# Regrouping the first loads of a convolution and scan kernel, folding the norm's affine step into its GELU, and splitting a group of keep-warm matmuls

## The chip, the cores and the metric

The kernel runs on the 8 cores of one Trainium2 chip (four cores on each of two dies). Each core computes one half of one of four images, with no traffic between cores. The metric is the device time of the slowest core in microseconds, as the median of the runs. The profile is of one execution and shows the slowest of its cores, core 4, unless another core is named.

## The reference, cut to what matters

Two blocks follow each other on x of shape (4, 32, 48, 48). Only the start of the first block is touched by the change:

```python
x = gelu(ln2d(conv1x1(inp, p1_w, p1_b), n1_g, n1_b))      # norm over the 32 channels of a pixel
x_cnn, attn_in = jnp.split(x, 2, axis=1)
x_cnn = gelu(dwconv3x3(x_cnn, dw_w, dw_b))                # 3x3, one filter per channel
...
qkv = dwconv3x3(conv1x1(x, qkv_w, qkv_b), qdw_w, qdw_b)   # on attn_in
q, k, v = jnp.split(qkv, 3, axis=1)                       # attention over channels, 8 heads
```

Behind it come the attention, a gated merge, a second norm and a gated product (the rest of block one), and then the second block: norm, a scan-like stage over the image in four orientations, and a small MLP.

## The kernel before, in words

The image is laid out on 128 partitions as 4 column phases times 32 channels (`Q4[r]` is the 32 rows of phase r), so that one partition holds every fourth column: 48 rows of 12 (`G`) pixels, 576 floats, treated as two halves of 288. The order of work is written out by hand: each engine has its own list of instructions (`block.sync`, `block.tensor`, `block.scalar`, `block.vector`, `block.gpsimd`) and waits on semaphores by name; nothing is reordered.

- **Loads (L278 to L282).** All are issued by SP, in this order: pack_a (194.5 KB), the halves of x (144 KB each, a semaphore each), pack_q (936 KB), pack_r, pack_d, pack_c. A pack is one DRAM array of 128 rows that holds many small weights side by side; `part(name)` is its slice of columns.
- **Head of TensorE's list (L312 to L346).** Six keep-warm matmuls on a zeroed tile (`keep_warm(n, b)`, L305: n matmuls of 128x128, each recorded as two instructions), a product that folds the centring into the first 1x1 convolution (L315, L316), one more keep-warm, the two halves of that convolution (L321), the two variances (L309), then, after `bias_ready`, three matmuls of 73 rows that put the padded-convolution bias of q, k and v into their banks (L328), twelve keep-warm matmuls (L329, counted on L305), and the first convolution (`convolve(CNN)`, L337), followed by those of q, k and v. Every convolution is 12 products, 3 row taps times 4 tiles of 32 output rows.
- **ScalarE (L648 to L661).** Table load, squares, logarithm and exponential of the variance, the GELU's table load (L652), the GELU of each half into `xb` (L655), and the moves of shifted phases into `xa` and `xb` (L659, L661).
- **VectorE (L805 to L825).** Zeroing, copy of the folded weight (L810), normalisation (L814) and its affine step with n1_g and n1_b (L817), copies of `xb` into `xa` (L821, L822), the zeroed right border (L824) and one shifted copy (L825). `xa` and `xb` are the image with a row of padding above and below, in two shifts of the phases, so that the three column taps of a 3x3 window lie on the rows that one product reads.
- **GpSimd (L1054 to L1071).** Zeroing, and, when pack_q has landed, bias_in times bias_dw (L1061, signals `bias_ready`) and the three products of the q, k and v weights (L1065, `qkv_ready`), later those of pack_d and pack_c (L1068 to L1071).

The bias product uses only the first `BIAS_ROWS` = 73 rows of its part of pack_q (8 tile halves times 9 taps, plus one).

Of the kernel before, what the change touches and what calls it, by code (L numbers as in the profile page):

```python
# [25 lines left out]
ALU = mybir.AluOpType  # L26
# [38 lines left out]
A_VECS = ["p1_b", "n1_g", "n1_b", "eps_a", "eps_b"]  # L65
# [12 lines left out]
PACKS = {"pack_a": PACK_A, "pack_q": PACK_Q, "pack_r": PACK_R, "pack_c": PACK_C, "pack_d": PACK_D}  # L78
# [16 lines left out]
def build(nc: bass.Bass, x, packs, out):  # L95
    ctx = ExitStack()
    with ctx:
# [8 lines left out]
        held = {n: sb(n + "_sb", [P, columns(pack)[1]]) for n, pack in PACKS.items()}  # L106
# [9 lines left out]
        xa, xb = sb("xa", [P, H + 2, G]), sb("xb", [P, H + 2, G])  # L116
# [44 lines left out]
        def rows_of(x4, c=None):  # L161

            return x4[:, 1:1 + H] if c is None else x4[:, 1 + HH * c:1 + HH * (c + 1)]
# [37 lines left out]
        def tokens_out(d):  # L201
# [25 lines left out]
        ZEROED = 7  # L227
        WARM = (6, 1, 12, 1, 4, 4)
# [3 lines left out]
        x_loaded = [sem(f"x_loaded{c}") for c in range(2)]  # L232
# [3 lines left out]
        (idle_ready, zeroed, xg_ready, moved, left_ready, right_zeroed, small_ready, w1g_ready, prep_ready, prep_taken,  # L236
         cen_ready, sq_ready, var_ready) = map(sem, [
            "idle_ready", "zeroed", "xg_ready", "moved", "left_ready", "right_zeroed", "small_ready", "w1g_ready",
            "prep_ready", "prep_taken", "cen_ready", "sq_ready", "var_ready"])
        (ln_done, rs_ready, unit_ready, tn_ready, xa_ready, xb_ready, bias_ready, qkv_ready, conv0_ready, cg_ready,  # L240
         squares_ready, ks_ready, qs_ready) = map(sem, [
            "ln_done", "rs_ready", "unit_ready", "tn_ready", "xa_ready", "xb_ready", "bias_ready", "qkv_ready", "conv0_ready",
# [33 lines left out]
        @block.sync  # L276
        def _(sp):
            sp.dma_start(held["pack_a"][:], packs["pack_a"]).then_inc(loaded["pack_a"], 16)  # L278
            for c in range(2):
                sp.dma_start(half(x_in, c), half(x, c)).then_inc(x_loaded[c], 16)  # L280
            for n in ("pack_q", "pack_r", "pack_d", "pack_c"):
                sp.dma_start(held[n][:], packs[n]).then_inc(loaded[n], 16)  # L282

            sp.wait_ge(zeroed, ZEROED)
            n = DIRS // 2 * XR * XP
            src, dst = (t[:].rearrange("p s d h w -> p s (d h w)").bitcast(F32) for t in (x1_parts, x2_parts))
            for i in range(2):
                sp.wait_ge(xl_ready, 2 * (i + 1))
                sp.dma_start(dst[P // 2:, :, n * i:n * (i + 1)], src[P // 2:, :, n * i:n * (i + 1)]).then_inc(x2_loaded[i], 16)  # L290

                last = n * (i + 1) - i
                sp.dma_start(dst[0:P // 2, :, n * i:last], src[0:P // 2, :, n * i + 1:last + 1]).then_inc(x2_loaded[i], 16)
            sp.wait_ge(fin_ready, 1)
            sp.dma_start(out, fin[:]).then_inc(stored, 16)
            sp.wait_ge(stored, 16)

        @block.tensor
        def _(pe):
# [30 lines left out]

            def convolve(g, taps=range(TAPS)):
                weights = w_cnn if g == CNN else w_qkv[:, g - 1]
                for k in taps:
                    for t in range(TILES):
                        a, c = divmod(t, 2)
                        last = mm(bank(CONV_BANK[g], HALF, slice(C * t, C * (t + 1))), weights[:, k, a],  # L337
                                  (xb if a else xa)[:, HH * c + k:HH * (c + 1) + k], start=(g == CNN and k == 0), stop=(k == TAPS - 1))
# [12 lines left out]
            mm(ps[:, TINY_BANK, 0:1], part("ci1"), pooled[:], start=True, stop=True).then_inc(ci1_in, 1)  # L351
            convolve(K)
            pe.wait_ge(ci_ready, 1)
            mm(ps[:, TINY_BANK, 1:2], part("ci2"), ci_hidden[:], start=True, stop=True).then_inc(ci2_in, 1)
            convolve(V, range(TAPS - 1))
# [23 lines left out]
            keep_warm(WARM[3], LATER_FREE_BANK)  # L379
# [47 lines left out]
            keep_warm(WARM[4], 7)  # L427
# [188 lines left out]
            keep_warm(WARM[5], 7)  # L616
# [14 lines left out]
        def _(act):  # L631
# [163 lines left out]
        def _(dve):  # L795
# [11 lines left out]
            v.memset(xa[P - C:P, 1:1 + H, 0:1], 0.0).then_inc(zeroed, 1)  # L807
# [4 lines left out]
            for c in range(2):  # L812
                dve.wait_ge(rs_ready, c + 1)
                v.scalar_tensor_tensor(out=half(tn, c), in0=bank(CEN_BANKS[c]), scalar=w_p1[:, P:P + 1], in1=half(rs, c),  # L814
                                       op0=ALU.add, op1=ALU.mult).then_inc(unit_ready, 1)
# [235 lines left out]
        def _(pool):  # L1051
# [43 lines left out]
def lay_out(v, turned):  # L1095

    packs = {n: np.zeros((P, columns(pack)[1]), np.float32) for n, pack in PACKS.items()}
# [46 lines left out]
    b_in = A("bias_in").reshape(P, 3, TILES, 2, CH)  # L1144
    b_dw = A("bias_dw").reshape(P, 3, TILES, 2, CH)
    valid = A("tap_valid").reshape(P, HH, G)
# [99 lines left out]
```

## Time and profile before

| | |
|---|---|
| time, median of 3 runs (lowest to highest) | 97.81 us (97.57 to 97.82) |
| span of the profiled execution, slowest core | 96.0 us (8 cores: 93.0 to 96.0) |
| TensorE busy | 83.8 us, 87% |
| VectorE, ScalarE, GpSimd busy | 49.5, 54.9, 19.6 us |
| moved by DMA | 5.45 MB |

The span runs from the first to the last instruction of a core.
### The profile page before, as it was taken

Reading aid. Unit: us, or ns where it says so; the run is one execution under the profiler, and the core shown is the slowest. Engines: PE = TensorE matmul, PEld = TensorE weight load, DVE = VectorE, ACT = ScalarE, POOL = GpSimd, SP = SyncE. Lnnn points to the kernel's source line nnn. Section 1 sums busy time; section 2 is a strip of 40 time slices with the busy share of each in tenths; the row PEclk is TensorE's granted clock in tenths of the full one; section 3 lists DMA queues with packets and bytes.
Section 4 is the critical chain, followed back from the end, with each engine's and each line's share of the span. In section 5 each row is a group of like instructions: output and inputs, shape, how many; then the busy total and the mean of one; then the engine's idle time right before and its main releaser. Section 6 shows DMA issues by size and latency. Waiting matters only on the chain.

```text
span 96.0 us, 1428 instructions; the slowest of 8 cores (93.0 to 96.0 us)
## 1 busy us (share of the span) xinstructions
PE 83.8 (87%) x540; PEld 56.9 (59%) x540; DVE 49.5 (52%) x122; ACT 54.9 (57%) x101; POOL 19.6 (20%) x24
## 2 busy tenths in 40 slices
PE   5948299999999997998799998999999989997670
PEld 5923179954566445645599965984975554345520
DVE  1000884003879525434990029890699999724210
ACT  5026951024684267659863287948498568573950
POOL 7300653800000091000000055005604800000000
PEclk9999955699999999999999999999999999999999
DMA  2899993000000000000007980000000000000001
GB/s 53 158 338 294 313 319 124 0 7 0 0 0 3 0 0 0 7 0 0 0 3 144 261 171 0 7 0 0 0 0 0 0 0 7 0 0 0 0 0 61
DMA packets 1734, 5.45 MB, mean 57 GB/s; under 512 B 192, under 2 KB 704, under 8 KB 1728
## 3 DMA queue, kind: packets, MB, share of 16 engines
q1 hardware_dynamic: 1728, 5.37, 20.4%
q8 instruction: 4, 0.07, 0.3%
q14 instruction: 2, 0.02, 0.0%
HBM read 3.84 MB, written 0.15 MB: 42 GB/s over the span
## 4 chain that ended last, share of the span: by engine, by line
PE 54%; DVE 17%; ACT 12%; DMA 9%; issue 4%; SPq 1%; POOL 1%; DVEq 0%
DMA pack_q_sb<-pack_q 9%; PE ps L337 7%; PE ps L305 5%; PE ps L579 4%; PE ps L328 3%; PE ps L466 3%; PE ps L500 3%; PE ps L471 3%; PE ps L467 3%; DVE bc_hi L967 2%; DVE bc_lo L969 2%; PE ps L439 2%; PE ps L388 2%; PE ps L627 2%; DVE yb L998 2%
## 5 line engine op out<-in xcount | busy, mean ns | idle before, releaser
L305 PE MATMUL ps<-idle 128*128 128x128 f32 x56 | 11.2, 370 | 1.0 <-DVE idle L805 1.0
L305 PEld LDWEIGHTS ps<-idle 128*128 128x128 f32 x56 | 10.6, 281 | 1.4 <-DVE idle L805 1.0
L1080 POOL TENSOR_TENSOR yb<-xc,zs 128x576 f32<-128x576 f32 (+1 forms) x4 | 5.9, 1480 | 26.9 <-ACT zs L728 26.9
L466 PE MATMUL ps<-x_parts,wc_hi 128*128 128x288 f32 (+1 forms) x24 | 7.3, 319 | 0.0
L467 PE MATMUL ps<-x_parts,wc_lo 128*128 128x288 f32 (+1 forms) x24 | 7.0, 306 | 0.0
L337 PE MATMUL ps<-xa,pack_q_sb 128*32 128x288 f32 x48 | 6.6, 410 | 0.0
L337 PE MATMUL ps<-xb,pack_q_sb 128*32 128x288 f32 x48 | 6.6, 410 | 0.0
L724 ACT ACTIVATE xc<-ps,pack_c_sb 128x576 f32<-128x576 f32 (+1 forms) x4 | 3.0, 762 | 4.6 <-PE ps L471 4.6
L500 PE MATMUL ps<-yb,pack_d_sb 128*128 128x288 f32 (+1 forms) x16 | 5.0, 436 | 0.4 <-DVE yb L998 0.4
L1073 POOL TENSOR_TENSOR wc_lo<-pack_d_sb,wc_hi 128x768 fp32r<-128x768 f32 x1 | 1.9, 1918 | 15.0 <-DVE wz_hi L900 15.0
L466 PEld LDWEIGHTS ps<-x_parts,wc_hi 128*128 128x128 f32 x24 | 4.5, 189 | 0.7 <-issue 0.7
L328 PE MATMUL ps<-pack_q_sb 73*128 73x288 f32 x6 | 3.0, 667 | 2.2 <-POOL pack_q_sb L1061 2.2
L309 PE MATMUL ps<-sq,pack_a_sb 128*128 128x288 f32 x12 | 4.0, 430 | 0.9 <-DVE sq L907 0.6
L471 PE MATMUL ps<-x_parts,wc_hi 128*128 128x288 f32 (+1 forms) x24 | 4.8, 307 | 0.0
L962 DVE COPY bs<-ps 64x312 f32<-64x312 f32 (+1 forms) x3 | 1.4, 470 | 6.5 <-PE ps L490 6.4
L496 PE MATMUL ps<-xc,w_dt 128*128 128x288 f32 (+1 forms) x16 | 4.7, 429 | 0.0
L467 PEld LDWEIGHTS ps<-x_parts,wc_lo 128*128 128x128 f32 x24 | 4.5, 190 | 0.0
L974 DVE TENSOR_SCALAR lg<-lg 128x576 f32<-128x576 f32 (+1 forms) x4 | 2.6, 662 | 3.2 <-ACT lg L732 3.2
L736 ACT ACTIVATE lg<-lg 128x576 f32<-128x576 f32 (+1 forms) x4 | 2.8, 702 | 2.5 <-DVE lg L974 2.5
L639 ACT ACTIVATE sq<-ps,w_p 128x288 f32<-128x288 f32 x2 | 1.0, 501 | 5.5 <-PE ps L321 5.5
L500 PEld LDWEIGHTS ps<-yb,pack_d_sb 128*128 128x128 f32 x16 | 2.8, 189 | 2.2 <-issue 0.9
L666 ACT ACTIVATE cg<-ps,pack_r_sb 128x288 f32<-128x288 f32 x1 | 0.5, 501 | 6.2 <-PE ps L337 6.2
(222 smaller groups left out, 203.4 us busy)
## 6 DMA issues: line engine op xcount, KB each, us to landing
x_parts<-x_parts SPq DMA_DIRECT2D x3, 338.0 KB, 4.8
pack_d_sb<-pack_d SPq DMA_DIRECT2D x1, 992.0 KB, 12.9
pack_r_sb<-pack_r SPq DMA_DIRECT2D x1, 966.5 KB, 10.6
pack_q_sb<-pack_q SPq DMA_DIRECT2D x1, 936.0 KB, 8.3
pack_c_sb<-pack_c SPq DMA_DIRECT2D x1, 373.5 KB, 13.3
x_parts<-x_parts SPq DMA_DIRECT2D x1, 337.5 KB, 6.0
x_in<-x SPq DMA_DIRECT2D x2, 144.0 KB, 4.2
pack_a_sb<-pack_a SPq DMA_DIRECT2D x1, 194.5 KB, 2.7
```

Of the source, the lines that this page charges most:

```text
L305: mm(ps[:, b, 0:P], idle[:], idle[:], start=True, stop=True)
L309: mm(bank(VAR_BANKS[c]), part("mean32"), half(sq, c), start=True, stop=True).then_inc(var_ready, 1)
L328: mm(bank(CONV_BANK[g]), w_bias[0:BIAS_ROWS, g - 1], part("tap_valid")[0:BIAS_ROWS], start=True, stop=False)
L337: last = mm(bank(CONV_BANK[g], HALF, slice(C * t, C * (t + 1))), weights[:, k, a], (xb if a else xa)[:, HH * c + k:HH * (c + 1) + k], star ...
L466: mm(here, wc_hi[:, kind, k], window(hi, kind, d, k), start=(k == 0), stop=False)
L467: mm(here, wc_lo[:, kind, k], window(hi, kind, d, k), start=False, stop=False)
L471: last = mm(here, wc_hi[:, kind, k], window(lo, kind, d, k), start=False, stop=(k == TAPS - 1))
L496: last = mm(bank(2 * sl + i, COLS[q // 2]), w_dt[:], xc[:, q, i, 0:COLS[q // 2]], start=True, stop=True)
L500: mm(bank(2 * sl + i, COLS[q // 2]), part("center64"), yb[:, q, i, 0:COLS[q // 2]], start=True, stop=True).then_inc(cenL_in, 1)
L579: last = mm(bank(b, HALF, slice(C * r, C * (r + 1))), weights[:, ph], src, start=True, stop=True)
L724: fn(tiles(xc, q), slot(sl, q), ACT.Silu, bias=part("conv_b")).then_inc(xc_ready, 1)
L1080: g.tensor_tensor(tiles(yb, q), tiles(xc, q), tiles(zs, q), ALU.mult).then_inc(xz_ready, 1)
```

## The change

- x is loaded as one transfer, first on SP's queue. pack_a shrinks to p1, center32 and p1_b and is issued by ScalarE, ahead of its first table load; behind it there comes pack_m (mean32 and the norm's vectors). pack_b, with bias_in, bias_dw and tap_valid, is loaded as 73 rows, second on SP's queue; pack_q keeps the rest. pack_r, pack_d and pack_c are as they were.
- GpSimd's bias product waits for pack_b, its q, k and v products for pack_q. TensorE's first variance waits for pack_m, its first convolution for pack_q, and the convolutions of q, k and v for one product each.
- The norm's affine step on VectorE is gone; the GELU has n1_g as its scale and n1_b as its bias.
- `xa` and `xb` get rows of 13 floats; the thirteenth column of phase 0 is zeroed at the start, so that the shifted copies are one move on ScalarE and three copies on VectorE in place of eight instructions.
- The twelve keep-warm matmuls become eight before the wait for `bias_ready` and six after the bias matmuls.

```diff
-PACK_A = [("p1", P), ("center32", P), ("mean32", P)] + [(v, 1) for v in A_VECS]
-PACK_Q = [("bias_in", 3 * P), ("bias_dw", 3 * P), ("tap_valid", HALF), ("w_cnn", TAPS * 2 * C),
-          ("qkv_in", 3 * CH), ("qkv_dw", 3 * TAPS * 2 * C)]
+PACK_A = [("p1", P), ("center32", P), ("p1_b", 1)]
+PACK_M = [("mean32", P)] + [(v, 1) for v in A_VECS]
+PACK_B = [("bias_in", 3 * P), ("bias_dw", 3 * P), ("tap_valid", HALF)]
+PACK_Q = [("w_cnn", TAPS * 2 * C), ("qkv_in", 3 * CH), ("qkv_dw", 3 * TAPS * 2 * C)]
...
+def pack_rows(name):
+
+    return BIAS_ROWS if name == "pack_b" else P
...
-        held = {n: sb(n + "_sb", [P, columns(pack)[1]]) for n, pack in PACKS.items()}
+        held = {n: sb(n + "_sb", [pack_rows(n), columns(pack)[1]]) for n, pack in PACKS.items()}
...
-        xa, xb = sb("xa", [P, H + 2, G]), sb("xb", [P, H + 2, G])
+        xa, xb = (sb(n, [P, H + 2, XP]) for n in ("xa", "xb"))
...
-        WARM = (6, 1, 12, 1, 4, 4)
+        WARM = (6, 1, 8, 6, 1, 4, 4)
...
-            sp.dma_start(held["pack_a"][:], packs["pack_a"]).then_inc(loaded["pack_a"], 16)
-            for c in range(2):
-                sp.dma_start(half(x_in, c), half(x, c)).then_inc(x_loaded[c], 16)
-            for n in ("pack_q", "pack_r", "pack_d", "pack_c"):
+            sp.dma_start(x_in[:], x).then_inc(x_loaded, 16)
+            for n in ("pack_b", "pack_q", "pack_r", "pack_d", "pack_c"):
                 sp.dma_start(held[n][:], packs[n]).then_inc(loaded[n], 16)
...
-            for c in range(2):
-                pe.wait_ge(x_loaded[c], 16)
+            pe.wait_ge(x_loaded, 16)
+            for c in range(2):
                 mm(bank(CEN_BANKS[c]), w_p1[:, 0:P], half(x_in, c), start=True, stop=True).then_inc(cen_ready, 1)
+            pe.wait_ge(loaded["pack_m"], 16)
             for c in range(2):
                 variance(LN_N1, c)
+            keep_warm(WARM[2], CONV_BANK[CNN])
...
             for g in (Q, K, V):
-                mm(bank(CONV_BANK[g]), w_bias[0:BIAS_ROWS, g - 1], part("tap_valid")[0:BIAS_ROWS], start=True, stop=False)
-            keep_warm(WARM[2], CONV_BANK[CNN])
+                mm(bank(CONV_BANK[g]), w_bias[:, g - 1], part("tap_valid"), start=True, stop=False)
+            keep_warm(WARM[3], CONV_BANK[CNN])
...
-            pe.wait_ge(xa_ready, 2)
+            pe.wait_ge(left_ready, 2)
             pe.wait_ge(xb_ready, 1)
-            pe.wait_ge(moved, 3)
+            pe.wait_ge(moved, 1)
             pe.wait_ge(zeroed, ZEROED)
+            pe.wait_ge(loaded["pack_q"], 16)
             convolve(CNN)
-            pe.wait_ge(qkv_ready, 3)
+            pe.wait_ge(qkv_ready, 1)
             convolve(Q)
...
+            for n in ("pack_a", "pack_m"):
+                act.dma_start(held[n][:], packs[n]).then_inc(loaded[n], 16)
             table(LOG_EXP)
...
-                fn(rows_of(xb, c), grid(half(tn, c)), ACT.Gelu).then_inc(xg_ready, 1)
-
-            for c in range(2):
-                act.wait_ge(xg_ready, c + 1)
-                fn(rows_of(xa, c)[Q4[3], :, 1:G], rows_of(xb, c)[Q4[3], :, 0:G - 1], ACT.Copy).then_inc(moved, 1)
-            act.wait_ge(right_zeroed, 1)
-            fn(rows_of(xb, 0)[Q4[0], :, 0:G - 1], rows_of(xa, 0)[Q4[0], :, 1:G], ACT.Copy).then_inc(moved, 1)
+                fn(rows_of(xb, c), grid(half(tn, c)), ACT.Gelu, bias=part("n1_b"), scale=part("n1_g")).then_inc(xg_ready, 1)
+
+
+            act.wait_ge(xg_ready, 2)
+            fn(rows_of(xa)[Q4[3], :, 1:G], rows_of(xb)[Q4[3], :, 0:G - 1], ACT.Copy).then_inc(moved, 1)
...
+            v.memset(xa[Q4[0], 1:1 + H, G:XP], 0.0).then_inc(zeroed, 1)
...
-                dve.wait_ge(unit_ready, c + 1)
-                v.tensor_scalar(half(tn, c), half(tn, c), part("n1_g"), part("n1_b"), ALU.mult, ALU.add).then_inc(tn_ready, 1)
...
-                v.tensor_copy(rows_of(xa, c)[0:P // 2], rows_of(xb, c)[0:P // 2]).then_inc(left_ready, 1)
-                v.tensor_copy(rows_of(xa, c)[Q4[2]], rows_of(xb, c)[Q4[2]]).then_inc(xa_ready, 1)
+                v.tensor_copy(rows_of(xa, c)[0:P - C], rows_of(xb, c)[0:P - C]).then_inc(left_ready, 1)
             dve.wait_ge(left_ready, 2)
-            v.memset(rows_of(xb)[Q4[0], :, G - 1:G], 0.0).then_inc(right_zeroed, 1)
-            v.tensor_copy(rows_of(xb, 1)[Q4[0], :, 0:G - 1], rows_of(xa, 1)[Q4[0], :, 1:G]).then_inc(xb_ready, 1)
+            v.tensor_copy(rows_of(xb)[Q4[0]], xa[Q4[0], 1:1 + H, 1:XP]).then_inc(xb_ready, 1)
...
+            pool.wait_ge(loaded["pack_b"], 16)
+            g.tensor_tensor(part("bias_in"), part("bias_in"), part("bias_dw"), ALU.mult).then_inc(bias_ready, 1)
             pool.wait_ge(loaded["pack_q"], 16)
-            g.tensor_tensor(part("bias_in"), part("bias_in"), part("bias_dw"), ALU.mult).then_inc(bias_ready, 1)
```

## Rows read from the trace of the kernel before

**Rows 1.** The page: head, TensorE's clock and DMA in forty slices, packets.
```profile
span 96.0 us, 1428 instructions; the slowest of 8 cores (93.0 to 96.0 us)
...
PEclk9999955699999999999999999999999999999999
...
GB/s 53 158 338 294 313 319 124 0 7 0 0 0 3 0 0 0 7 0 0 0 3 144 261 171 0 7 0 0 0 0 0 0 0 7 0 0 0 0 0 61
DMA packets 1734, 5.45 MB, mean 57 GB/s; under 512 B 192, under 2 KB 704, under 8 KB 1728
```
**Rows 2.** Spans and mean granted clock of two other cores.
```profile
core 2: 93.2 us, clock 0.981
...
core 6: 93.0 us, clock 0.980
```
**Rows 3.** Chain of waits before L337 (start, us, what); cores 4, 2, 6.
```profile
2.09 8.28 DMA pack_q_sb<-pack_q
...
10.44 1.00 POOL pack_q_sb L1061
...
11.49 2.97 PE ps L328 x6
14.46 4.73 PE ps L305 x24
19.19 3.05 PE ps L337 x48
...
16.32 3.05 PE ps L337 x48
...
10.10 2.67 PE ps L328 x6
...
16.16 3.05 PE ps L337 x48
```
**Rows 4.** Timeline of core 4 (start, us, engine, line, [idle before]): GELU to last copy.
```profile
10.30 1.28 ACT L652 ACT_TABLE_LOAD   x1
...
11.60 0.78 ACT L655 ACTIVATE xb<-tn 128x288 f32<-128x288 f32 x2
...
14.27 0.42 ACT L661 ACTIVATE xb<-xa 32x264 f32<-32x264 f32 x1 [1.14 <-DVE xb L824]
```
**Rows 5.** Windows, core 4: busy PE, PEld, DVE, ACT, POOL; granted clock, DMA share, GB/s.
```profile
0.00:3.50 3.50, 2.46 (x11) 2.46 (x12) 0.32 (x3) 1.28 (x1) 2.71 (x9) 1.00 0.59 122
...
5.00:10.40 5.40, 2.74 (x10) 1.27 (x8) 0.83 (x2) 2.86 (x7) 0.00 (x0) 1.00 1.02 318
...
15.00:16.50 1.50, 1.50 (x9) 1.50 (x9) 0.54 (x3) 0.00 (x0) 0.52 (x1) 0.50 0.23 92
...
9.30:11.50 2.20, 0.01 (x1) 0.01 (x1) 1.90 (x4) 2.15 (x4) 1.06 (x2) 1.00 0.96 308
11.80:18.50 6.70, 6.70 (x26) 5.94 (x25) 3.24 (x12) 1.73 (x5) 3.93 (x6) 0.50 0.49 166
```
**Rows 6.** Timeline of core 2, TensorE.
```profile
11.91 1.72 PE L328 MATMUL ps<-pack_q_sb 73*128 73x288 f32 x6 [1.20 <-POOL pack_q_sb L1061]
13.47 2.84 PE L305 MATMUL ps<-idle 128*128 128x128 f32 x24
```
**Rows 7.** Timeline of core 4: the first issue, the second half of x.
```profile
0.72 0.38 SPq L278 DMA_DIRECT2D pack_a_sb<-pack_a  x1
...
7.17 0.75 PE L321 MATMUL ps<-x_in,w_p 128*128 128x288 f32 x2 [1.42 <-DMA x_in<-x]
```
**Rows 8.** Timeline of core 6, where both halves of x were in time.
```profile
10.07 0.78 ACT L655 ACTIVATE xb<-tn 128x288 f32<-128x288 f32 x2
```
**Rows 9.** Timeline of core 4: users of the later loads.
```profile
15.98 1.80 POOL L1068 TENSOR_TENSOR pack_d_sb<-pack_d_sb 128x768 f32<-128x768 f32 x1 [2.77 <-DMA pack_d_sb<-pack_d]
...
20.91 0.50 ACT L666 ACTIVATE cg<-ps,pack_r_sb 128x288 f32<-128x288 f32 x1 [6.22 <-PE ps L337]
...
27.50 0.48 PE L369 MATMUL ps<-pack_c_sb 32*128 32x128 f32 x2
```

More of the change, by code:

```diff
@@ L77 @@
           ("turn", P), ("turn_back", P)]
-PACKS = {"pack_a": PACK_A, "pack_q": PACK_Q, "pack_r": PACK_R, "pack_c": PACK_C, "pack_d": PACK_D}
+PACKS = {"pack_a": PACK_A, "pack_m": PACK_M, "pack_b": PACK_B, "pack_q": PACK_Q, "pack_r": PACK_R, "pack_c": PACK_C, "pack_d": PACK_D}
+def pack_rows(name):
+    return BIAS_ROWS if name == "pack_b" else P
 def columns(pack):
@@ L226, in build @@
         Q4 = [slice(C * r, C * (r + 1)) for r in range(R)]
-        ZEROED = 7
-        WARM = (6, 1, 12, 1, 4, 4)
+        ZEROED = 8
+        WARM = (6, 1, 8, 6, 1, 4, 4)
         loaded = {n: sem(n + "_loaded") for n in PACKS}
-        x_loaded = [sem(f"x_loaded{c}") for c in range(2)]
+        x_loaded = sem("x_loaded")
         turned = [sem(f"turned{d}") for d in range(DIRS)]
@@ L235, in build @@
         stored = sem("stored")
-        (idle_ready, zeroed, xg_ready, moved, left_ready, right_zeroed, small_ready, w1g_ready, prep_ready, prep_taken,
+        (idle_ready, zeroed, xg_ready, moved, left_ready, small_ready, w1g_ready, prep_ready, prep_taken,
          cen_ready, sq_ready, var_ready) = map(sem, [
-            "idle_ready", "zeroed", "xg_ready", "moved", "left_ready", "right_zeroed", "small_ready", "w1g_ready",
+            "idle_ready", "zeroed", "xg_ready", "moved", "left_ready", "small_ready", "w1g_ready",
             "prep_ready", "prep_taken", "cen_ready", "sq_ready", "var_ready"])
-        (ln_done, rs_ready, unit_ready, tn_ready, xa_ready, xb_ready, bias_ready, qkv_ready, conv0_ready, cg_ready,
+        (ln_done, rs_ready, tn_ready, xb_ready, bias_ready, qkv_ready, conv0_ready, cg_ready,
          squares_ready, ks_ready, qs_ready) = map(sem, [
-            "ln_done", "rs_ready", "unit_ready", "tn_ready", "xa_ready", "xb_ready", "bias_ready", "qkv_ready", "conv0_ready",
+            "ln_done", "rs_ready", "tn_ready", "xb_ready", "bias_ready", "qkv_ready", "conv0_ready",
             "cg_ready", "squares_ready", "ks_ready", "qs_ready"])
@@ L337, in convolve @@
                         last = mm(bank(CONV_BANK[g], HALF, slice(C * t, C * (t + 1))), weights[:, k, a],
-                                  (xb if a else xa)[:, HH * c + k:HH * (c + 1) + k], start=(g == CNN and k == 0), stop=(k == TAPS - 1))
+                                  (xb if a else xa)[:, HH * c + k:HH * (c + 1) + k, 0:G], start=(g == CNN and k == 0), stop=(k == TAPS - 1))
                     if k == TAPS - 1:
                         last.then_inc(conv0_ready, 1)
-            pe.wait_ge(xa_ready, 2)
+            pe.wait_ge(left_ready, 2)
             pe.wait_ge(xb_ready, 1)
-            pe.wait_ge(moved, 3)
+            pe.wait_ge(moved, 1)
             pe.wait_ge(zeroed, ZEROED)
+            pe.wait_ge(loaded["pack_q"], 16)
             convolve(CNN)
-            pe.wait_ge(qkv_ready, 3)
+            pe.wait_ge(qkv_ready, 1)
             convolve(Q)
@@ L351, in _ @@
             mm(ps[:, TINY_BANK, 0:1], part("ci1"), pooled[:], start=True, stop=True).then_inc(ci1_in, 1)
+            pe.wait_ge(qkv_ready, 2)
             convolve(K)
@@ L354, in _ @@
             mm(ps[:, TINY_BANK, 1:2], part("ci2"), ci_hidden[:], start=True, stop=True).then_inc(ci2_in, 1)
+            pe.wait_ge(qkv_ready, 3)
             convolve(V, range(TAPS - 1))
@@ L376, in _ @@
             last.then_inc(later_ready, 1)
-            keep_warm(WARM[3], LATER_FREE_BANK)
+            keep_warm(WARM[4], LATER_FREE_BANK)
             pe.wait_ge(mix_ready, 1)
@@ L426, in _ @@
             mm(bank(X1_BANK), part("f2"), half(xprod, 0), start=True, stop=True).then_inc(x1_in, 1)
-            keep_warm(WARM[4], 7)
+            keep_warm(WARM[5], 7)
             def turn_tokens(d, n):
@@ L650, in _ @@
             squares(cen_ready, w_p1[:, P:P + 1])
+            act.wait_ge(loaded["pack_m"], 16)
             deviations(LN_N1, part("eps_a"))
@@ L805, in _ @@
             v.memset(idle[:], 0.0).then_inc(idle_ready, 1)
-            v.memset(xa[P - C:P, 1:1 + H, 0:1], 0.0).then_inc(zeroed, 1)
+            v.memset(xa[Q4[3], 1:1 + H, 0:1], 0.0).then_inc(zeroed, 1)
+            v.memset(xa[Q4[0], 1:1 + H, G:XP], 0.0).then_inc(zeroed, 1)
             v.memset(x2_parts[0:P // 2, :, DIRS - 1, XR - 1, XP - 1:].bitcast(F32), 0.0).then_inc(zeroed, 1)
@@ L1095, in lay_out @@
 def lay_out(v, turned):
-    packs = {n: np.zeros((P, columns(pack)[1]), np.float32) for n, pack in PACKS.items()}
+    packs = {n: np.zeros((pack_rows(n), columns(pack)[1]), np.float32) for n, pack in PACKS.items()}
     where = {name: (packs[n], at) for n, pack in PACKS.items() for name, at in columns(pack)[0].items()}
@@ L1143, in lay_out @@
         A("qkv_in")[C * r + CH:C * (r + 1)] = qkv.T
-    b_in = A("bias_in").reshape(P, 3, TILES, 2, CH)
-    b_dw = A("bias_dw").reshape(P, 3, TILES, 2, CH)
-    valid = A("tap_valid").reshape(P, HH, G)
+    b_in = A("bias_in").reshape(BIAS_ROWS, 3, TILES, 2, CH)
+    b_dw = A("bias_dw").reshape(BIAS_ROWS, 3, TILES, 2, CH)
+    valid = A("tap_valid").reshape(BIAS_ROWS, HH, G)
     for tile in range(TILES):
```

8 lines of the change are left out of this document (4 added, 4 removed).

## The prediction, made before the changed kernel had run

> **What bounds the kernel now.** I read the head of the page first: the slowest core's span is 96.0 us and the median of the runs 97.81, so 1.81 us lie outside the span. I sum against the span and add 1.81. TensorE is busy 87% of the span, but its clock row shows three slices near half speed between about 12 and 19 us, and the loads run at some 300 GB/s until about 15 us [rows 1]. All the edits of the change lie before the first convolution (L337), so the next question is whether what follows it is a fixed length. It is: the chain of waits starts L337 at 19.19 us on core 4 (span 96.0), at 16.32 on core 2 (93.2) and at 16.16 on core 6 (93.0) [rows 2, 3]. The rest is 76.8, 76.9 and 76.8 us. So the time is the start of L337 on the slowest core, plus 76.8, plus 1.81; all I need is that start.
>
> The chain before it on core 4: pack_q is under way until 10.37 us, GpSimd multiplies the bias weights for 1.00, TensorE runs six bias instructions (L328) for 2.97 and then twenty-four keep-warm ones for 4.73 [rows 3]. The data path (norm, GELU, shifted copies) ends at 14.69 us, when the last copy (L661) is done [rows 4]. That is 4.5 us early. TensorE's own queue, bias load first, sets the end; the data path doesn't.
>
> The clock belongs to this. From 9.3 to 11.5 us core 4's TensorE works for 0.01 us; from 11.8 to 18.5 it is granted half speed (1.2 GHz), and the slice that ends at 19.2 averages 0.6, so it is back at 2.4 GHz near 18.6, some 7.1 us after the bias work began [rows 1, 5]. On core 2 the same two groups run at full clock and take 1.72 and 2.84 us [rows 6].
>
> **The change, part by part.**
>
> *Data path.* x comes first on SP's queue as one transfer, pack_a (now p1, center32 and its bias) on ScalarE's, pack_m behind it. On core 4 the second half of x is worked on only at 7.17, after a wait of 1.42 us for the load [rows 7]. Core 6, whose timeline has no such wait, runs its GELUs from 10.07 to 10.85, against 11.60 to 12.38 on core 4 [rows 4, 8]. So an early x is worth up to 1.5 us on this path. ScalarE's two issues, near 0.4 us each by SP's first [rows 7], stand before its first table load (1.28 us by L652's [rows 4]), and nothing uses that before x has been multiplied: free. The affine step folded into the GELU removes one VectorE instruction per half, which stands beside the table load in front of the GELUs (10.30 to 11.58 [rows 4]): at most the 0.02 us between that load and the first GELU. The shifted copies took from 12.38 to 14.69, 2.3 us, on two engines [rows 4]; with four instructions for eight, the longest of them over both halves (under twice L661's 0.42 for one half), I take 1.3: ready near 12.1 us by core 6's GELUs, between 11.7 and 13.2 by the bounds. All of it is worth nothing at the end unless the bias chain comes early enough. The padding column costs one small memset at the start, ahead of all loads: free. Of the waits made finer, qkv_ready and the pack_q wait lie behind the bias work; so they cost nothing while the products are done during the bias and warm instructions.
>
> *The bias load.* This decides. bias_in, bias_dw and tap_valid leave pack_q for pack_b: 73 rows of 1056 floats, 308 KB, second on SP's queue, with GpSimd's bias product behind it. The rest of pack_q is 418 KB where it was 958, and each load following on SP comes after pack_b. No row shows a transfer of 73 rows. What the rows show is how the others are dealt out. The program has twelve transfers (x in two, five packs, four x_parts copies, out), and the page of the profile counts 192 packets under 512 B: the twelve signals on each of sixteen engines [rows 1]. All twelve have 128 or 64 rows, which sixteen divides. Dealt in unequal shares, 73 rows are at most five to an engine, 21 KB; at the 19.9 GB/s of one engine while the queues are full (318 GB/s over 16 [rows 5]) that is 1.1 us. Dealt in equal shares only, 73, a prime, goes to one engine, 308 KB. At 19.9 GB/s that is 15.5 us; where engines are mostly idle a busy one moves 92 GB/s over 16 x 0.23, 25.0 GB/s [rows 5], which makes 12.3 us. The bounds of this term are thus 1.1 and 15.5 us. The rows I have are all of the equal kind, sixteen signals each, so I take one engine. The rate: the later loads (418 + 990 + 1016 + 382 KB) keep the other engines full for about 175 KB each, 8.8 us, and while these run this engine has its 19.9; afterwards it has 25.0. That gives 14.1; if the single engine holds the later loads back, it runs alone, 12.3. I take 13.5.
>
> The Trainium skill, "DMA: Bandwidth & Descriptors", section "Why a DMA increments its semaphore by 16 and not by 1", says that a transfer runs on the largest number of engines, up to 16, that divides the slowest dimension of both sides, and names 127 partitions as a case of one engine. By that rule pack_b takes the long end; by full spreading the sum would be the first rival's below. The trace's sixteen signals per transfer agree with it but don't test it.
>
> *The sum.* By 3.5 us core 4 has moved 3.5 x 122 = 427 KB [rows 5], about x and pack_a (295 and 132 KB), so pack_b's rows start to flow near 3.3. It lands near 3.3 + 13.5 = 16.8. GpSimd's product and the two hand-overs take 1.12 (10.37 to 11.49 [rows 3]): bias work starts at 17.9. TensorE has then idled since about 9.3 (its variances, then sixteen warm instructions at core 2's rate, 1.9 us [rows 6]; the norm needs its variances some 2.7 us before the GELUs at 10.07 [rows 8]) for 8.6 us, where 2.2 us of idleness stood before the fall on core 4 [rows 5]. So it works at half clock: 2.97 for the bias, and half of 4.73, 2.37, for the second keep-warm group, now 6 of 12 matmuls. L337 starts at 23.25. If the clock returns 7.1 us after the bias work began, 1.8 us of convolution run at half speed and lose half of that, 0.9; on core 6, whose clock returned earlier, the bias and warm groups together took 6.06 us against 7.70 [rows 3], and there nothing would be lost. I take 0.7 for the slowest of eight cores. In effect L337 starts at 23.95 against 19.19: +4.8 us, **102.6**.
>
> What hides the rest: pack_q's share on that engine (26 KB, 1.0 us) lands near 17.9, before its products are due. pack_r, pack_d and pack_c follow there with about 2.5, 2.5 and 1.0 us, so near 20.4, 22.9 and 23.9. pack_r is first needed on the path by ScalarE's GELU after the first convolution (20.91 now [rows 9], 25.7 then). pack_d goes through GpSimd's 1.80 us product [rows 9], and TensorE wants it and pack_c at L369, 27.5 now [rows 9], 32.3 then. Each has 5 us or more to spare.
>
> **Rivals.**
> 1. *pack_b spreads over the engines* (faster side). Bytes up to and with pack_b are 803 KB: the first two slices move 127 and 379 KB, and the rest at the third's 338 GB/s ends at 5.7 us [rows 1]. The same arithmetic puts pack_q of before (1452 KB with what is ahead) at 7.7, and it landed at 10.37 [rows 3], as loads overlap; so pack_b lands between 5.7 and 8.3 and the bias weights are ready by 9.4, as the first keep-warm group ends. TensorE never idles long: bias 1.72, six warm matmuls 1.4 (half of 2.84) [rows 6], L337 at 12.5, after the data's 12.1. That is 6.7 us earlier, less some 0.8 for a core whose clock comes late: 91.9. It decides if pack_b lands before about 8.5 us; up to about 12.0 it would still be no loss (12.0 + 1.12 + 5.34 + 0.7 = 19.2). For it: nothing in the rows forbids unequal shares. Against: none shows them. Chance 0.11.
> 2. *It spreads, but the clock falls all the same*: bias and warm at half speed, 5.34 us from 9.4, then 0.9 lost: 15.6, or 94.2. An idle stretch of 2.2 us was enough on core 4 [rows 5]. Chance 0.03.
> 3. *The head start and the wait cancel*: one engine running well above every row, with pack_b landing at 12.0. No row has such a rate. 97.8, chance 0.01.
>
> **How the numbers follow.** The one-engine case has 0.85. Its own ends: start 2.3, 12.3 us, no clock loss: bias at 15.7, L337 at 21.1, 99.7; start 3.7, 15.5 us, 1.0 of sharing with pack_a and pack_m, 0.9 clock: bias at 21.3, in effect 27.6, 106.2. The range is these, 99.7 to 106.2. It leaves out the two faster rivals, 0.14, and some 0.05 of tails. Faster by over 0.3% 0.14, within 0.3% 0.01, slower 0.85; 0.3% is about what a measurement of this kernel can tell from no change.
>
> **What would show it.** Right: GpSimd's bias product waits for pack_b until 15 to 19 us; the sum over the engines' traffic is at full rate until about 12 us and then a thin tail of some 25 GB/s; bias instructions near 0.5 us each; GELUs done by 11.5 and VectorE and ScalarE then idle for ten microseconds; L337 to the end still 76.8. Wrong: the product before 10 us sinks the main step; a tail with L337 but the rest not 76.8 long means a later load has come onto the path; bias at 0.3 us each means the clock step is wrong.

## The result and the profile of the changed kernel

The changed kernel takes 106.69 us (median of four runs, 106.35 to 107.01) against 97.69 us (97.09 to 97.82) for the kernel before beside it. The ratio is 1.093, 95% interval 1.086 to 1.100. The forecast was 102.6 us with a range of 99.7 to 106.2: the direction and the main mechanism held, but the size was too small, and the time lies 0.5 us beyond the upper end. The profiled execution took 106.48 us with a span of 104.7, so 1.78 us lie outside the span.

The page of the changed kernel, as in [rows 1]:

```profile
span 104.7 us, 1433 instructions; the slowest of 8 cores (101.6 to 104.7 us)
...
PEclk9999997555899967999999999999999999999999
...
GB/s 60 241 275 324 299 88 25 26 27 12 6 0 0 0 3 0 0 0 6 0 0 0 47 224 232 29 6 0 0 0 0 0 0 0 6 0 0 0 0 56
DMA packets 1808, 5.22 MB, mean 50 GB/s; under 512 B 193, under 2 KB 577, under 8 KB 1802
```

Each slice is 2.6 us. The loads run at full rate for five slices, and then a tail of 25 to 27 GB/s lasts until about 24 us. The packets under 512 B show who makes it. The prediction reads them as one signal from each engine that takes part in a transfer. There are thirteen transfers now; twelve with sixteen signals and one with a single signal make 193. The 73-row transfer rides on one engine. TensorE's clock row has one trough as before, later, and a second one (6, 7) at 37 to 41 us that the kernel before doesn't have in its row.

The chain of waits on core 0, the slowest (start, us, what), as in [rows 3]:

```profile
1.16 17.57 DMA pack_b_sb<-pack_b
...
18.80 1.00 POOL pack_b_sb L1068
...
19.84 3.25 PE ps L334 x6
23.09 2.56 PE ps L309 x12
25.66 3.77 PE ps L343 x48
29.43 0.31 PE ps L358 x2
...
35.77 1.24 PE ps L384 x10
```

The bias load is one piece of the chain from 1.16 to 18.73. Against core 4 of before, the bias work starts 8.35 us later (11.49 to 19.84); bias and keep-warm matmuls are 1.88 us shorter (7.70 to 5.82), because half of the second keep-warm group has moved ahead; the first 48 instructions of the convolution take 3.77 for 3.05, the price of a late clock; and what follows them takes 104.7 − 29.43 = 75.27 us, where 96.0 − 22.24 = 73.8 stood before. Together 8.35 − 1.88 + 0.72 + 1.5 = 8.7, the difference of the spans.

The timeline of core 0 (start, us, engine, line, [idle before]) holds what the new order did to the others:

```profile
18.80 0.99 POOL L1068 TENSOR_TENSOR pack_b_sb<-pack_b_sb 73x384 f32<-73x384 f32 x1 [15.56 <-DMA pack_b_sb<-pack_b]
...
8.59 2.29 PE L313 MATMUL ps<-sq,pack_m_sb 128*128 128x288 f32 x4 [0.78 <-DMA pack_m_sb<-pack_m]
...
13.20 1.15 ACT L667 ACTIVATE xb<-tn,pack_m_sb 128x288 f32<-128x288 f32 x2
...
14.72 0.45 DVE L832 COPY xb<-xa 32x576 f32<-32x576 f32 x1
```

GpSimd stands still for 15.56 us. The data path ends at 15.2 us, not 12.1. It costs nothing here, since the bias comes at 19.84. But it is later than in the kernel before (14.69 in [rows 4]), although the affine step (one instruction per half) and four of the eight shifting instructions are gone, and the variance matmuls waited for pack_m from ScalarE's queue.

Windows of core 0 (busy PE, PEld, DVE, ACT, POOL; granted clock, DMA share, GB/s): the tail, the bias work, and one microsecond of the second trough.

```profile
15.00:18.00 3.00, 0.00 (x0) 0.00 (x0) 0.17 (x1) 0.02 (x1) 0.00 (x0) 0.81 0.07 27
...
19.90:23.00 3.10, 3.10 (x7) 2.25 (x8) 0.90 (x6) 0.00 (x0) 1.59 (x3) 0.50 0.06 25
...
38.00:39.00 1.00, 1.00 (x5) 0.30 (x4) 0.55 (x7) 0.50 (x1) 0.00 (x0) 0.50 0.02 8
```

A DMA share of 0.06 is one engine of sixteen, at 25 to 27 GB/s. At 38 us TensorE is at 1.2 GHz although it is busy in the whole of 33 to 37 us (between 19.9 and 33 us it idles for 0.13 in all); what it did just before are the ten instructions of L384, each with one moving column. Core 1 has 1.00 in the same microsecond; of the eight cores only 0 and 2 have the second trough.

### The profile page after: what moved, and what is told of

It reads as the page before. It is cut to its first block, busy times and chain, and to the rows that moved or that the text cites. A ratio compares the mean times of both kernels' runs of the same rounds, so it can differ in the third digit from the quotient of the medians.

```text
span 104.7 us, 1433 instructions; the slowest of 8 cores (101.6 to 104.7 us)
## 1 busy us (share of the span) xinstructions
PE 89.5 (85%) x544; PEld 59.9 (57%) x544; DVE 47.5 (45%) x118; ACT 54.8 (52%) x99; POOL 19.5 (19%) x24
## 4 chain that ended last, share of the span: by engine, by line
PE 49%; DMA 17%; DVE 15%; ACT 11%; issue 4%; POOL 1%; SPq 0%; DVEq 0%
DMA pack_b_sb<-pack_b 17%; PE ps L343 7%; PE ps L588 3%; PE ps L334 3%; PE ps L309 3%; PE ps L475 3%; PE ps L509 3%; PE ps L476 2%; PE ps L480 2%; PE ps L397 2%; DVE bc_hi L974 2%; DVE bc_lo L976 2%; PE ps L448 2%; PE ps L636 2%; DVE yb L1005 1%
## 5 line engine op out<-in xcount | busy, mean ns | idle before, releaser
L309 PE MATMUL ps<-idle 128*128 128x128 f32 x60 | 12.3, 376 | 1.0 <-DVE idle L815 1.0
L309 PEld LDWEIGHTS ps<-idle 128*128 128x128 f32 x60 | 11.7, 285 | 1.7 <-DVE idle L815 1.0
L334 PE MATMUL ps<-pack_b_sb 73*128 73x288 f32 x6 | 3.2, 714 | 5.9 <-POOL pack_b_sb L1068 5.9
L343 PE MATMUL ps<-xa,pack_q_sb 128*32 128x288 f32 x48 | 7.3, 445 | 0.0
L343 PE MATMUL ps<-xb,pack_q_sb 128*32 128x288 f32 x48 | 7.3, 445 | 0.0
L313 PE MATMUL ps<-sq,pack_m_sb 128*128 128x288 f32 x12 | 4.9, 528 | 1.5 <-DMA pack_m_sb<-pack_m 0.8
L334 PEld LDWEIGHTS ps<-pack_b_sb 73*128 73x128 f32 x6 | 1.9, 329 | 6.7 <-POOL pack_b_sb L1068 6.1
L313 PEld LDWEIGHTS ps<-sq,pack_m_sb 128*128 128x128 f32 x12 | 2.5, 234 | 3.8 <-DMA pack_m_sb<-pack_m 1.6
L343 PEld LDWEIGHTS ps<-xa,pack_q_sb 128*32 128x32 f32 x48 | 2.6, 119 | 2.7 <-issue 1.1
## 6 DMA issues: line engine op xcount, KB each, us to landing
pack_b_sb<-pack_b SPq DMA_DIRECT2D x1, 301.1 KB
```

The costliest lines, as they stand in the source:

```text
L309: mm(ps[:, b, 0:P], idle[:], idle[:], start=True, stop=True)
L313: mm(bank(VAR_BANKS[c]), part("mean32"), half(sq, c), start=True, stop=True).then_inc(var_ready, 1)
L334: mm(bank(CONV_BANK[g]), w_bias[:, g - 1], part("tap_valid"), start=True, stop=False)
```

## The experiments

Four questions were asked: is it the number of rows, what does the single engine's transfer consist of, what are the other edits worth, and where does the second trough come from. All ratios are to the kernel before, measured beside each.

### The number of rows: 74, 76, 80

Only the height of pack_b changes; the added rows are zero and go through the bias product and the bias matmuls as zeros, which leaves the result as it is. The edit of the 80-row kernel, with 74 and 76 in the others:

```diff
-    return BIAS_ROWS if name == "pack_b" else P
+    return 80 if name == "pack_b" else P
-    b_in = A("bias_in").reshape(BIAS_ROWS, 3, TILES, 2, CH)
+    b_in = A("bias_in").reshape(-1, 3, TILES, 2, CH)
...
```

> The changed kernel with pack_b padded to 74 = 2 x 37 rows. Theory A: two engines, 37 rows each at the 0.20 us a row took on one engine, 7.5 us: it lands near 11.5 us, bias work from 12.6, first convolution near 18.4, time 98 to 100. Rival B: 106 to 107.

> The changed kernel with pack_b padded to 76 = 4 x 19 rows. Theory A: four engines, 19 rows each, about 4 us: it lands near 8 us, time 91 to 94. Rival B: 106 to 107.

> The changed kernel with pack_b padded from 73 to 80 rows (seven zero rows; 338 KB for 308). Theory A (a transfer is dealt in equal shares, so 73 rows lie on one engine): 80 rows are five on each of sixteen engines; GpSimd's bias product starts between 6 and 9 us instead of 18.8, the first convolution near 12.5 to 13.5 instead of 25.66, and the time falls from 106.7 to 91 to 93. Rival B (pack_b is late because it is small, second in the queue and interleaved with a second queue's loads): seven rows more change nothing, 106 to 107.

Packets of the three, from the pages of 74, 76 and 80 rows (the last from the second run of that kernel, described below; the first has the same 208):

```profile
DMA packets 1810, 5.23 MB, mean 52 GB/s; under 512 B 194, under 2 KB 578, under 8 KB 1804
```
```profile
DMA packets 1814, 5.23 MB, mean 54 GB/s; under 512 B 196, under 2 KB 580, under 8 KB 1808
```
```profile
DMA packets 1830, 5.25 MB, mean 57 GB/s; under 512 B 208, under 2 KB 592, under 8 KB 1824
```

With 73, 74, 76 and 80 rows the transfer has 1, 2, 4 and 16 signals (193, 194, 196, 208 less the 192 of the other twelve). 74 is 2 x 37, 76 is 4 x 19, 80 is 16 x 5. One row more or less decides. The rule of the Trainium skill, "DMA: Bandwidth & Descriptors", section "Why a DMA increments its semaphore by 16 and not by 1" (the largest number up to 16 that divides the rows), gives just these four numbers; here the traces agree with it and test it.

The times follow. 74 rows: 102.22 us in one run, with the chain of core 0

```profile
1.16 14.57 DMA pack_b_sb<-pack_b
...
15.80 1.00 POOL pack_b_sb L1068
...
16.84 3.25 PE ps L334 x6
```

that is 3.0 us earlier than in the changed kernel. On the mean of the eight cores the product starts at 14.50 us against 19.17, 4.7 us earlier and not the 7 expected; the expected 98 to 100 us were missed too. With half the rows per engine the transfer doesn't take half the time; why not, no run separates. 76 rows: 99.04 us in one run, where 91 to 94 were expected. pack_b is near time there (its product starts between 9.2 and 11.9 us), but the slowest core has a new chain:

```profile
1.15 9.14 DMA pack_m_sb<-pack_m
...
12.63 3.42 PE ps L309 x16
16.05 1.47 PE ps L334 x6
...
18.85 3.05 PE ps L343 x48
```

The variance waits until 10.30 us for pack_m, 66 KB on ScalarE's queue. (The profile counts a KB as 1024 bytes: its 301.1 KB for pack_b are the 308 of this text.) With 80 rows the median was 97.3 us (95.09 to 98.06), above the 91 to 93 expected and spread too widely for a ratio, so that kernel was run again on another chip:

> rows80 once more (80 rows, pack_a and pack_m on ScalarE's queue), beside the all-SP order of rows80_sp on another day's chip, for an interval. Theory (a small load on ScalarE's queue is served late on some core in each run): 95 to 98, with a spread over 2 us, at least 1.5 us above rows80_sp's 93.5. Rival (rows80's 97.3 was a disturbed chip): 93 to 94.5.

It took 95.14 us (94.37 to 96.84), ratio 0.970 (0.964 to 0.976). So the changed kernel with seven more rows is 3% faster than the kernel before, where with 73 it is 9% slower. But it, too, is above 91 to 93. The chain of its slowest core, 5, begins

```profile
0.73 4.13 DMA pack_a_sb<-pack_a
...
6.55 2.04 PE ps L325 x4
8.59 2.05 PE ps L313 x4
10.64 2.34 PE ps L309 x16
...
15.77 3.05 PE ps L343 x48
```

pack_a, 128 KB and issued first on ScalarE's queue, lands at 4.86 us, on other cores of that run at up to 5.8.

### All loads on SP's queue

> The changed kernel with pack_b padded to 80 rows (as in rows80) and all loads on SP's queue, in the order pack_a, x, pack_m, pack_b, pack_q, pack_r, pack_d, pack_c; ScalarE issues no load. It tests what bound rows80 next. Theory: beside SP's full queue a small load on ScalarE's queue is served late (pack_a landed at 4.1 to 6.1 us there, pack_m up to 10.3 in rows76, against 3.4 for pack_a ahead of all on SP). So here pack_a lands near 3.4 us on every core, pack_m before 7, pack_b near 8; the first convolution starts at 12.5 to 14.5 us and the median is 92 to 95, clearly under rows80's 97.3, with less spread. Rival: the two queues were harmless and the late norm comes from x being first and whole, or from the half-speed matmuls of the first ten microseconds; then the first convolution still starts at 15 to 17.8 us and the time is 96 to 98.

```diff
-            sp.dma_start(x_in[:], x).then_inc(x_loaded, 16)
-            for n in ("pack_b", "pack_q", "pack_r", "pack_d", "pack_c"):
+            sp.dma_start(held["pack_a"][:], packs["pack_a"]).then_inc(loaded["pack_a"], 16)
+            sp.dma_start(x_in[:], x).then_inc(x_loaded, 16)
+            for n in ("pack_m", "pack_b", "pack_q", "pack_r", "pack_d", "pack_c"):
...
-            for n in ("pack_a", "pack_m"):
-                act.dma_start(held[n][:], packs[n]).then_inc(loaded[n], 16)
```

93.53 us (93.39 to 94.12), ratio 0.959 (0.953 to 0.965). From issue to landing pack_a takes 2.2 to 3.0 us over the eight cores, where it took 3.4 to 5.1 from ScalarE's queue in the run just above, 1.7 us more on the mean. That the second queue is the reason isn't shown: this edit changes the queue and the order together. In the run above x was issued at the same moment as pack_a, and both landed together (x 3.1 to 4.6 us after its issue); here pack_a has the engines to itself at first. The two ratios (0.970 and 0.959) were taken on different chips and their intervals overlap, so the size of the gain isn't certain either. The chain of core 1, nearly the slowest, is now x, then TensorE itself:

```profile
1.16 4.42 DMA x_in<-x
...
5.71 2.26 PE ps L326 x4
7.97 2.05 PE ps L314 x4
10.02 1.78 PE ps L310 x16
11.80 1.46 PE ps L335 x6
13.26 1.34 PE ps L310 x12
14.60 3.05 PE ps L344 x48
```

The rival named TensorE's slow start, and it has a part. The four matmuls on x run in about 2.25 us on some cores and in about 1.24 on others, as on core 3 of this run:

```profile
5.76 1.21 PE L326 MATMUL ps<-x_in,w_p 128*128 128x288 f32 x4 [0.55 <-DMA x_in<-x]
```

With two queues they are slow (2.24 us or more) on five of eight cores, with one queue on three (2.26), which delays the norm by 1 us and often slows the variances behind them as well. So part of the 1.3 us by which the first convolution starts earlier (13.44 us against 14.78 on the mean of the cores) is TensorE's, and these runs don't divide it.

> The changed kernel (pack_b with its 73 rows) with all loads on SP's queue in the order pack_a, x, pack_m, pack_b, pack_q, and so on. Theory: while pack_b rides on one engine, nothing else of the load order matters: pack_a is early and the norm is done by 12 us instead of 15, and it waits longer for the bias. pack_b is issued some 0.8 us later than in the changed kernel, so it lands 0 to 1 us later: 106.7 to 108. Rival (the queue for ScalarE carries part of the loss): 105 or less.

The same order with 73 rows: 108.12 us (107.22 to 108.44), ratio 1.106 (1.094 to 1.117), at the upper end of what was expected. pack_b is issued at 2.10 us instead of 1.16 (the line is core 2's, the slowest), and the bias product starts at 20.34 us on the mean of the cores against 19.17 in the changed kernel.

```profile
2.10 0.32 SPq L287 DMA_DIRECT2D pack_b_sb<-pack_b  x1
```

So while pack_b is late, an early pack_a is worth nothing and a late issue of pack_b costs its full length. The late pack_a and pack_m cost the changed kernel nothing only because the bias load covers them.

### pack_b alone on the wires

> The changed kernel, but SP waits until pack_b (73 rows) has landed before it issues pack_q, pack_r, pack_d and pack_c. It measures the rate of the single engine without other loads. If the rate that I took too high (13.5 us forecast, 15.3 measured) was lost to the other engines' loads: near 12.3 us from first row to landing, GpSimd's bias product near 16 instead of 18.8, and the time some 2 us below 106.7, less what the later loads now cost (pack_q lands near 17.5, before its products). If the single engine is slow by itself: product at 18.8 as before, and the time equal or later, since pack_q then comes 1.5 us behind it.

```diff
                 sp.dma_start(held[n][:], packs[n]).then_inc(loaded[n], 16)
+                if n == "pack_b":
+                    sp.wait_ge(loaded["pack_b"], 16)
```

106.22 us (105.55 to 107.58), ratio 1.085 (1.075 to 1.094). The page's traffic:

```profile
GB/s 44 145 26 26 26 26 16 59 305 237 380 108 0 0 3 0 0 0 6 0 0 3 80 237 217 0 6 0 0 0 0 0 0 0 6 0 0 0 0 57
```

One engine alone moves 26 GB/s, so 308 KB take 11.8 us. pack_b lands at 16.9 us on the mean of the cores (product at 16.96, between 16.30 and 18.07), so its rows flow from about 5.1 us. That is where nearly all of the other traffic is over: the first two slices (5.2 us) hold 490 KB, and x, pack_a and pack_m are 495. In the changed kernel the product is at 19.17 on the mean: the loads issued behind pack_b cost 2.2 us. How they do it isn't shown. They may take turns on its engine; but an estimate by which one engine is only slower while all sixteen are busy fits as well: 19.9 GB/s [rows 5] from 5.1 us to 14.2, about where the other loads end, and 26 from there, gives a landing at 19.1. With the 2.2 us taken away the kernel is still 8.5% slower than before: the single engine is the loss, contention a supplement. The expected gain of some 2 us isn't there in the time (106.22 against 106.69). On the mean of the cores the convolution starts 2.1 us earlier (23.81 against 25.90), but the span is only 1.5 us shorter (101.8 against 103.3), as the clock comes back later within the first convolution (whose 48 instructions take 3.66 us for 3.26); and the slowest core, core 1, has the second trough: it needs 79.15 us from its start at 24.55 (103.7 − 24.55), where core 7, which starts latest (24.92), needs 78.0.

### The split by itself, in the kernel before

> The kernel before with one edit: bias_in, bias_dw and tap_valid leave pack_q for a pack of their own with 73 rows, issued behind x on SP, and the bias product waits for that. Data path, keep-warm order (all twelve matmuls behind the bias) and ScalarE as before. Theory (the one-engine transfer is the whole loss): pack_b lands at 18 to 20 us, the bias starts at 19 to 21, and with twelve keep-warm matmuls behind it instead of six the time is some 1 to 2.5 us above the changed kernel's 106.7: 107 to 109. Rival (the loss needs ScalarE's loads or the folded data path beside it): under 104.

> The same edit of the kernel before, with 80 rows for 73. Theory: pack_b lands near 7.5 us, bias and keep-warm matmuls end by 12 to 14 us, and now the old data path decides: its copies ended at 12.9 to 14.7 us in the kernel before, so the first convolution starts at 13.5 to 15.5 us and the time is 93 to 95; the data-path edits, worth nothing while the bias was late, are then the difference to rows80_sp (93.5), 0 to 1.5 us. Rival: the early bias is worth nothing without the data-path edits, 96 or more.

```diff
-PACK_Q = [("bias_in", 3 * P), ("bias_dw", 3 * P), ("tap_valid", HALF), ("w_cnn", TAPS * 2 * C),
+PACK_B = [("bias_in", 3 * P), ("bias_dw", 3 * P), ("tap_valid", HALF)]
+PACK_Q = [("w_cnn", TAPS * 2 * C),
...
-            for n in ("pack_q", "pack_r", "pack_d", "pack_c"):
+            for n in ("pack_b", "pack_q", "pack_r", "pack_d", "pack_c"):
...
-            pool.wait_ge(loaded["pack_q"], 16)
+            pool.wait_ge(loaded["pack_b"], 16)
```

With 73 rows: 108.73 us, ratio 1.113 (1.107 to 1.118). With 80 rows, the same edit: 94.36 us, ratio 0.965 (0.960 to 0.970). One number in the shape of one tensor makes 14 us. The chains of the slowest cores, 73 rows (core 1) and then 80 rows (core 3):

```profile
2.09 18.36 DMA pack_b_sb<-pack_b
...
20.52 1.00 POOL pack_b_sb L1063
```
```profile
2.09 6.12 DMA pack_b_sb<-pack_b
...
8.28 1.00 POOL pack_b_sb L1063
...
9.33 1.72 PE ps L329 x6
11.05 2.68 PE ps L306 x24
...
13.90 3.12 PE ps L338 x48
```

The split alone carries the whole loss of the change, and with 80 rows nearly the whole gain: 0.965 without the data-path edits, 0.959 with them and the reordered loads, in overlapping intervals.

### The data-path edits alone

> Only the data-path edits: affine step folded into the GELU, padded rows and the four shifted copies, x as one transfer behind pack_a on SP. The packs are those of the kernel before (bias weights in pack_q, 128 rows), and TensorE's order too (twelve keep-warm matmuls behind the bias). The forecast gave these edits nothing at the end: the copies end at 12 to 13.5 us instead of 14.7, the bias product still at 10.4 to 11.4 decides, the first convolution starts at 16 to 19.2 us, 97.4 to 98.1, no difference. Rival (the norm path carries some of the time on the slowest core): 0.5 us or more faster, 97.2 or less.

The packs are those of before; the folded affine, the padded rows, the four copies and x as one transfer stay. 97.18 us (95.72 to 97.96), ratio 0.990 (0.982 to 0.997): a small gain where none was expected. The chain of core 5 shows where it comes from:

```profile
1.62 7.73 DMA pack_q_sb<-pack_q
...
9.42 1.00 POOL pack_q_sb L1062
...
10.46 2.88 PE ps L331 x6
13.35 4.82 PE ps L308 x24
18.16 3.05 PE ps L340 x48
```

pack_q is issued at 1.62 us instead of 2.09 [rows 3], since x is one issue for two. The bias product starts at 9.42 instead of 10.44 on the slowest core; from issue to landing pack_q takes as long as before (8.0 us on the mean of eight cores in both), and on that mean the product starts at 9.66 instead of 10.18. So about 0.5 us is what the issue gives, and the rest is which core came last. The convolution starts at 18.16 instead of 19.19. By this chain it is the shorter list of SP that gains, and not the norm; no run has the shorter list without the data-path edits.

### The second fall of the clock

> The changed kernel with one keep-warm matmul (128 columns) ahead of each of the five one-column matmuls near 36 us. It tests the second fall of TensorE's clock (37.3 to 40.8 us on core 0, 36.2 to 39.6 on core 2), which cost some 1.5 us. Theory A: the fall follows from what TensorE does in the stretch of tiny matmuls just before; then no core shows half speed between 36 and 41 us, every core's mean clock is 0.95 or above, the five extra matmuls cost 0.6 us or less, and the time is 105.3 to 106.3. Theory B: the fall has nothing to do with that stretch (some cores fall whatever runs there); then one to three cores still show 0.935 and the time is 106.7 to 107.8.

```diff
+                keep_warm(1, LATER_FREE_BANK)
                 last = mm(later[:, 3 * P + n:3 * P + n + 1], weights, vector, start=True, stop=True)
```

107.28 us (106.88 to 108.95), ratio 1.098 (1.089 to 1.107). In the profile all eight cores are at 1.00 from 34 to 43 us, as in this window of core 0:

```profile
38.00:39.00 1.00, 1.00 (x6) 0.30 (x2) 0.00 (x0) 0.28 (x1) 0.00 (x0) 1.00 0.03 8
```

That agrees with theory A and proves little: in the thirteen other profiles the fall strikes 11 of 104 cores, so a profile with none of eight can be chance. The mean clocks of the other runs can't decide it either (3 of 32 are at 0.935 or less, against 13 of 32 in the changed kernel), because they don't tell the falls apart: with 73 rows and all loads on SP's queue cores 0 and 1 have 0.934 without a second fall, and with pack_b alone core 1 has 0.951 with one. And no time was won: 107.28 us lies in theory B's range. The five filling matmuls took 1.2 us, twice what was expected (cores whose first convolution lost nothing need 78.0 to 78.2 us from L343 to their end, 76.8 to 76.9 in the changed kernel), about what the fall costs. Both theories stay open.

The same fall stands in other kernels at the same place. This is core 3 of the split with 80 rows, whose ten one-column instructions (L377 there) end at about 24.5 us:

```profile
24.00:26.00 2.00, 2.00 (x12) 1.24 (x13) 1.97 (x12) 0.07 (x1) 0.00 (x0) 0.68 0.01 4
26.00:28.00 2.00, 2.00 (x6) 0.72 (x6) 0.14 (x3) 0.50 (x1) 0.00 (x0) 0.50 0.00 0
28.00:30.00 2.00, 2.00 (x9) 0.87 (x8) 1.10 (x4) 0.50 (x1) 0.00 (x0) 0.97 0.00 0
```

Core 1 with 76 rows shows it too, core 7 in the second run with 80 rows and cores 2, 4 and 7 with 74, and in the kernels with 73 rows cores 1 and 2 with pack_b alone and core 2 with all loads on SP, each just behind those ten instructions. On the core above it made 78.5 us from the convolution's start to the end (92.4 − 13.90). That core and the one with 76 rows had pack_b in time, so a late bias load isn't needed for the fall. It comes behind the stretch of tiny matmuls; whether they cause it, and why it strikes one core and not another (two of eight in the changed kernel's profile, none in that of the kernel before), these runs leave open.

### A version that beats both

> rows80_sp with keep-warm groups moved, WARM (6, 3, 5, 4, 1, 4, 4) for (6, 1, 8, 6, 1, 4, 4): two more matmuls while TensorE waits for x, five fewer in the stretch where TensorE itself is the chain (on its core 1 the sixteen and twelve instructions of 1.78 and 1.34 us lie on the way to the first convolution at 14.60). Theory: on such cores the first convolution starts 1 us earlier, and where x is late the first matmuls, which took 2.26 us instead of 1.5 after an idle wait, stay fast: 92.0 to 93.2. Rival (TensorE slows down when it has less to do): no gain or a loss, 93.5 or more.

```diff
-        WARM = (6, 1, 8, 6, 1, 4, 4)
+        WARM = (6, 3, 5, 4, 1, 4, 4)
```

on top of the 80-row kernel with all loads on SP: 92.92 us (92.4 to 94.32), ratio 0.950 (0.945 to 0.954), the lowest time of all. It beats the kernel before, but that it beats the 80-row kernel it was made from (93.53, ratio 0.959) isn't shown: the two ran on different chips and their intervals touch. On core 1 the convolution starts at 13.86 instead of 14.60, but on the mean of the eight cores it starts at 13.50 against 13.44, and the slowest start is 14.97 against 14.70. The other half of the theory failed: the first x matmuls still took 1.92 us for four on the slowest core.

## Where the prediction held, and which steps failed

*Which chain bounds.* Right. The time is the start of the first convolution plus a constant, on every core but two: cores 1, 3 and 5 need 77.0, 76.9 and 76.8 us from it to their end, the 76.8 of the forecast.

*pack_b goes to one engine.* Right, by the single signal and the 25 to 27 GB/s tail; the padded versions show it as cause. Rival 1 (spreading over the engines) is what the 80-row kernels do. It gave 91.9 us; they took 92.92 to 97.3, since x and pack_a then decide, which it had too early, and TensorE's slow start, which it didn't have.

*When it lands.* This step failed. I let the rows flow from 3.3 us and take 13.5 us, 16.8. What failed is mainly the beginning. The run with pack_b alone puts it at about 5.1 us, when nearly all of x, pack_a and pack_m (495 KB) have moved; the forecast took 3.3, where all engines together had moved 427 KB in the kernel before. The length was nearly right: 14.0 us beside the other loads on the mean of the cores, 13.6 on core 0 (18.73 − 5.1). The forecast had worked out 14.1 by the rates of its rows and took 13.5 as a choice between that and 12.3; alone it was 11.8. Bias work started at 19.84 instead of 17.9: 1.9 us too low.

*Bias and keep-warm at half clock.* Right in kind, 5.82 us for 5.34: 0.5 too low. TensorE had idled for 5.90 us before it and not for 8.6, as its first keep-warm group came later; the clock fell all the same. The loss in the first convolution, 0.7 us, was 0.72.

*L337 to the end still 76.8.* This step failed on the slowest core: 79.0 (104.7 − 25.66), of which 0.72 is the late clock and 1.5 the second trough. The forecast put nothing for a second fall: I had read the 76.8 off three cores that don't have it, and no core of that profile does. It can't be told whether other runs of the kernel before have it, as their record is a mean clock per core. That the slowest of eight cores is likely to be one of those struck is what the forecast lacked; why the clock falls there stays open.

The sum of the misses is 1.9 + 0.5 + 0 + 1.5 = 3.9, and 102.6 + 3.9 = 106.5 is the profiled run. All have one sign, so nothing cancelled; without the 1.5 of the second fall the time would have been near 105, within the range.

*Data-path edits worth nothing.* Right in the changed kernel. By themselves they bring 1%, by the chain through the missing issue on SP, which the forecast had counted for x only. Data ready at 12.1 us was wrong, 15.2: I took pack_a and pack_m from ScalarE's queue as in time, and the GELU at 0.78 us where the folded form took 1.15.

*Later loads hidden.* Right: after the first convolution the chain has no load.

## What to carry to other kernels

Before a tensor is cut out for an early load, look at its number of rows: 73, 74, 76 and 80 rows, 308 to 338 KB, took 106.7, 102.2, 99.0 and 95.1 us in the changed kernel here (74 and 76 in one run each; 80 had 97.3 in its first four). Pad to a multiple of sixteen, and count the small packets of the page to see that each transfer has its sixteen signals. Look at the order of the issues, which follow each other by 0.47 us on one queue; a second queue brought nothing here, as pack_a, issued on it beside x, landed later than at the head of the one queue. And a gain at the end of a chain must be read against what is next in line; here the bound went from the bias load to pack_a and pack_m, then to x and TensorE itself.

## What was not expected of the hardware

A single engine with 4224-byte rows moved 26 GB/s alone and took 2.2 us longer for 308 KB beside the other loads. A load of 128 KB issued on ScalarE's queue beside x landed 3.4 to 5.1 us after its issue, and 2.2 to 3.0 us at the head of SP's. TensorE's clock fell to half speed with TensorE busy in the whole of 33 to 42 us (core 0 of the changed kernel), behind ten one-column instructions, on some cores, and cost 1.5 us. And TensorE was slower than its row of the clock says near the start: in the 80-row kernel with all loads on SP, core 1 took 2.26 us for L326's four instructions and core 3 took 1.21 for the same four, with a granted clock of 1.00 in both. The 1.00 can't be read there, as the clock's record may not have begun: in the same kernel the first twelve keep-warm instructions take 2.93 us at a shown 1.00, where the twelve behind the bias take 1.50. The ratio of 1.9 is near that of the two clock levels; that it is the clock is an inference.
